# A decoder block on 8 cores: first keys and values of the cross-attention projected during the scan, sixteen-head attention in a new order of its units, new orders of all queues

## The chip, the cores and the metric

The kernel runs on the 8 cores of one Trainium2 chip, two sequences on each core, the same program on all. The metric is the device time in microseconds of the slowest core. Each core has one in-order queue for each of its engines: TensorE (PE, matmuls and transposes), VectorE (DVE), ScalarE (ACT), GpSimd (POOL), and SyncE (SP), which only issues DMAs here. Engines wait for each other by semaphores alone.

## The reference

For each of 16 sequences of 256 tokens of width 128, with a context of 1601 rows of width 128, six stages follow each other, each of the form x = layernorm(x + f(x)). All arithmetic is fp32.

```python
x = _layernorm(x + local_and_latent_attention(x))                  # A
x = _layernorm(x + slot_attention(x, ctx))                         # B: 3 rounds, each ends in a GRU
x = _layernorm(x + experts_attention(x))                           # C, below
x = _layernorm(x + selective_scan(x))                              # D: 16 states for each of 256 channels, step by step
x = _layernorm(x + cross_attention(ctx, latents=x, mask))          # E, below
x = _layernorm(x + experts(x))                                     # F

# C: 16 heads of width 64, 8 experts, 2 of them chosen for each token and head
q, k   = x @ Wq[h], x @ Wk[h]
v      = sum over e of mix_v[t, h, e] * (x @ Wv[e])                # mix_v: the sigmoid of the top two gates
attn   = softmax(q * scale @ k.T) @ v
res    = sum over h, e of mask_o[t, h, e] * (attn[h] @ Wo[e])

# E: 8 heads of width 64, 256 queries, 1601 + 256 keys
kv_in  = concat([_ln(ctx), _ln(x)])
k, v   = split(kv_in @ w_kv)
q      = _ln(x) @ w_q
out    = _ln(softmax(q * scale @ k.T, masked) @ v @ w_out)
```

## The kernel before

Each stage of each sequence is written as one generator for each engine: c_tensor, c_vector, c_scalar and c_pool for C, and so on. The names of the sequences in the orders are p (sequence 0) and q (sequence 1). `weave` joins generators by a string for each engine (TURNS): "p1 q2" is one step of p's generator, then two of q's. So the string alone sets the order of an engine's queue, and an engine waits where the instruction at the head of its queue waits. Other letters are the set-up of weights (s), statistics of the context (m, n), the normalisation of the context, stage H, which fills the rows of kvT (h and k, functions h_tensor and h_scalar), and w, for fillers.

In the order before, sequence 1 leads and sequence 0 follows at a distance of about one stage. Working memory of a sequence is one tensor for each, area0 and area1, of which each stage carves its tiles; PSUM has eight banks, four for each sequence: pc, three banks, or pf in stage E, and the single bank ph.

Stage C works in 16 units of two heads (CU = 16), 8 for each of the two query tiles of 128 tokens (CQ = 8). A unit has scores (PE L1358), a maximum (DVE L1460), an exponential (ACT L1543), transposes (PE L1370) with ScalarE's copy (L1551), the product with the values (PE L1381), its spread to eight experts with their weights (c_prod_vector, DVE L1471, from PSUM), and the sum over heads, done by 8 transposes that accumulate in ph (c_sums, PE L1406; two records in the trace for each fp32 matmul instruction, so 16 for each unit). When a query tile is through, ScalarE copies ph to gT (c_turned_scalar) and PE folds gT with Wo (PE L1389).

The values of C are mixed in eight parts: GpSimd multiplies gates and projections (c_pool, L1590, 128 x 2048 elements), VectorE reduces over the experts (c_v_vector, L1454). Part m of them waits for the reduction of part m-2. The reductions stand in VectorE's queue behind the first seven units, one for each. Ahead of them VectorE picks the top two gates by 12 steps (c_pick, L1431 to L1446). Line 1402 is a matmul of zeros that clears ph ahead of the sums.

The scan of D runs on VectorE; PE spreads its inputs to the partitions (L1622, L1655) and sums its outputs (L1677). Stage E projects keys by parts of 512 rows (e_keys, L1890) and values by tiles of 128 rows (e_values, L1906) for each pair of heads. In its start keys of the first pair go to ph and one bank of pf in turn, chosen by e_room; VectorE copies the first two parts, ScalarE the others.

KEEP_WARM is the number of filler matmuls for each sequence (warm_tensor, L1416): an identity times an identity into ph, which nobody reads. L576 writes X behind the normalisation of a stage; the end of a stage below is the end of its last such write.

Of the kernel before, what the change touches and what calls it, by code (L numbers as in the profile page):

```python
# [7 lines left out]
ACT = mybir.ActivationFunctionType  # L8
# [6 lines left out]
P = 128  # L15
TT = S // P
# [4 lines left out]
KEEP_WARM = (193, 0)  # L21
# [20 lines left out]
    "vector":  # L42
# [22 lines left out]
    "pool":  # L65
        "p2 q2 h1 k3 h2 q8 p8",
}


# [2402 lines left out]
```

## Time and profile before

| | us |
|---|---|
| median of 3 runs | 796.6 |
| lowest and highest run | 796.18, 802.45 |
| profiled execution, slowest core | 800.53 |
| span of that core (core 4), from first to last instruction | 798.6 |
| spans of the other cores | 788.3 to 792.3 |
| PE, DVE, ACT, POOL busy on core 4 | 721.2, 551.1, 372.4, 88.2 |

The time of a run is that of its slowest core, with some 2 us around its span. Ends of the stages on core 4, by VectorE's last write of X:

| stage | sequence 1 | sequence 0 |
|---|---|---|
| B | 220.5 | 277.5 |
| C | 363.8 | 443.1 |
| D | 451.3 | 521.1 |
| E | 775.6 | 760.9 |

The span is cut at these ends in the rows below: to the end of 1/B, of 0/B, of 1/C, of 0/C, of 0/D, of 1/E, and the rest. The clock in these rows is the granted clock of TensorE, as a share of 2.4 GHz.

### The profile page before, as it was taken

The numbers are of one execution on the slowest core, as the hardware profiler recorded it, in microseconds if no ns is written. First come the engines' busy times: TensorE is split into PE (matmuls) and PEld (weight loads), VectorE is DVE, ScalarE is ACT, GpSimd is POOL, SyncE is SP. The second block draws the span as 40 slices with busy tenths as digits, with TensorE's granted clock in tenths as the row PEclk, the third lists the DMA queues.
The fourth block names the chain that finished last, engine by engine and source line by source line (L and its number), as shares of the span: only waits on it lengthen the run. The fifth ranks groups of instructions, "written<-read, shape, count | busy, mean of one in ns | idle before, by whom it ended". The sixth has DMA issues, their size and how long they took to land.

```text
span 798.6 us, 13152 instructions; the slowest of 8 cores (788.3 to 798.6 us)
## 1 busy us (share of the span) xinstructions
PE 721.2 (90%) x5058; PEld 540.6 (68%) x5058; DVE 551.1 (69%) x1249; ACT 372.4 (47%) x927; POOL 88.2 (11%) x55
## 2 busy tenths in 40 slices
PE   2899997999999899998888888999999999998974
PEld 1677676989878788997767555556655666775641
DVE  3977757766679997777888889775454455443287
ACT  0336565665754265433752155144464446447510
POOL 2000202000027428540000000000000000000000
PEclk9969979999999999999999999999999999999975
DMA  6740000000000000000000000000000000000000
GB/s 145 188 120 2 1 1 1 1 1 2 1 1 1 1 1 2 1 1 1 1 1 1 1 0 1 1 1 1 1 2 2 1 1 2 1 1 2 1 2 13
DMA packets 20923, 10.11 MB, mean 13 GB/s; under 512 B 5806, under 2 KB 20604, under 8 KB 20860
## 3 DMA queue, kind: packets, MB, share of 16 engines
q1 hardware_dynamic: 20860, 9.26, 4.7%
q8 instruction: 40, 0.66, 0.3%
q14 instruction: 23, 0.19, 0.1%
HBM read 9.00 MB, written 0.26 MB: 12 GB/s over the span
## 4 chain that ended last, share of the span: by engine, by line
PE 62%; DVE 24%; ACT 7%; issue 5%; DMA 1%; SPq 1%; DVEq 0%; ACTq 0%
PE ps L1958 7%; PE ps L1972 7%; PE ps L1943 6%; PE ps L1406 5%; PE ps L999 4%; PE ps L1008 4%; DVE area L1778 3%; PE ps L1906 3%; ACT area L2165 3%; PE ps L1890 2%; PE ps L1381 2%; DVE area L1471 2%; PE ps L661 2%; PE ps L692 2%; PE ps L1677 2%
## 5 line engine op out<-in xcount | busy, mean ns | idle before, releaser
L2174 ACT ACTIVATE area<-ps 128x512 f32<-128x512 f32 (+1 forms) x128 | 70.6, 569 | 114.9 <-PE ps L1958 114.8
L2072 DVE CUSTOM_DVE_ANT_0 area<-ps,area 128x512 f32<-128x512 f32 (+1 forms) x128 | 82.0, 684 | 60.6 <-PE ps L1943 60.6
L1590 POOL TENSOR_TENSOR area<-area 128x2048 f32<-128x2048 f32 x16 | 71.7, 4501 | 152.7 <-DVE area L1490 119.2
L1958 PEld LDWEIGHTS ps<-ident,area 128*128 128x128 f32 (+1 forms) x480 | 52.6, 140 | 48.4 <-issue 25.4
L1958 PE MATMUL ps<-ident,area 128*128 128x128 f32 (+1 forms) x480 | 74.0, 282 | 5.1 <-ACT area L2165 3.5
L1972 PE MATMUL ps<-area 128*64 128x128 f32 (+1 forms) x960 | 74.0, 282 | 0.2 <-ACT area L2174 0.2
L1943 PE MATMUL ps<-area 64*128 64x512 f32 (+1 forms) x256 | 65.4, 598 | 6.1 <-DVE area L2072 2.7
L1406 PE MATMUL ps<-ident,area 128*128 128x128 f32 x512 | 65.3, 283 | 0.0
L1972 PEld LDWEIGHTS ps<-area 128*64 128x64 f32 (+1 forms) x960 | 50.5, 135 | 19.3 <-issue 18.3
L1406 PEld LDWEIGHTS ps<-ident,area 128*128 128x128 f32 x512 | 61.9, 198 | 1.7 <-issue 1.2
L1543 ACT ACTIVATE c_prob<-ps,area 128x256 f32<-128x256 f32 x64 | 29.7, 470 | 65.2 <-DVE area L1460 63.4
L2165 ACT ACTIVATE area<-area 128x1857 f32<-128x1857 f32 x32 | 58.6, 1835 | 0.8 <-DVE area L2117 0.7
L1471 DVE TENSOR_TENSOR area<-area,ps 128x1024 f32<-128x1024 f32 x32 | 38.6, 1215 | 18.8 <-PE ps L1381 18.7
L1416 PE MATMUL ps<-ident 128*128 128x128 f32 x386 | 50.1, 277 | 0.0
L1416 PEld LDWEIGHTS ps<-ident 128*128 128x128 f32 x386 | 47.2, 192 | 4.2 <-issue 3.5
L1255 ACT ACTIVATE area<-ps,area 128x256 f32<-128x256 f32 (+1 forms) x78 | 36.3, 472 | 26.9 <-DVE area L1201 26.3
L1008 PEld LDWEIGHTS ps<-area 128*128 128x128 f32 (+1 forms) x312 | 39.4, 191 | 3.7 <-DVE area L1193 1.8
L999 PE MATMUL ps<-area 128*128 128x256 f32 (+1 forms) x156 | 39.5, 384 | 2.3 <-DVE area L1210 2.1
L1008 PE MATMUL ps<-area 128*128 128x129 f32 (+1 forms) x312 | 40.9, 276 | 0.3 <-DVE area L1193 0.2
L1201 DVE TENSOR_REDUCE area<-ps 128x2 f32<-128x512 f32 (+1 forms) x42 | 27.2, 650 | 17.4 <-PE ps L999 17.1
L1814 ACT ACTIVATE area<-area,d_A 128x255 f32<-128x255 f32 x64 | 27.0, 496 | 22.2 <-DVE area L1778 20.8
L1454 DVE TENSOR_REDUCE area<-area 128x256 f32<-128x2048 f32 x16 | 36.4, 2278 | 0.8 <-POOL area L1590 0.8
(347 smaller groups left out, 1342.4 us busy)
## 6 DMA issues: line engine op xcount, KB each, us to landing
area<-in_ctx SPq DMA_DIRECT2D x4, 768.0 KB
kvT<-in_L_ffn_Wq SPq DMA_DIRECT2D x1, 512.0 KB, 5.1
kvT<-in_L_ffn_Wk SPq DMA_DIRECT2D x1, 512.0 KB, 6.3
e_wkv<-in_L_xattn_w_kv SPq DMA_DIRECT2D x1, 512.0 KB, 4.1
f_we<-in_L_ffn_We SPq DMA_DIRECT2D x1, 512.0 KB
e_mask<-in_mask_BxS_bf SPq DMA_DIRECT2D x2, 200.1 KB, 7.8
X<-in_x SPq DMA_DIRECT2D x2, 128.0 KB, 3.0
kvT<-in_L_ffn_Wv SPq DMA_DIRECT2D x1, 256.0 KB, 6.1
```

The lines of the kernel that those rows point to most:

```text
L999: o = pe.matmul(B_SCORES[g % 2][0:rows(m), S * (m % 2):S * (m % 2) + S], z.pT[:, P * m:P * m + rows(m)], z.qk, start=True, stop=True)
L1008: o = pe.matmul(pa[:, 1, S * j:S * j + P + 1], z.att[0:rows(m), m % B_RING, P * j:P * j + P], z.pw[0:rows(m), m % B_RING, :], start=m == 0 ...
L1406: m = pe.matmul(ph[:, P * c:P * c + P], z.prod[u % 2][:, r, 2 * c:2 * c + 2, :].rearrange("p e d -> p (e d)"), ident[:, :], start=False, s ...
L1416: pe.matmul(ph[:, S:S + P], ident[:, :], ident[:, :], start=True, stop=True)
L1471: mark(v, "vector", v.tensor_tensor(z.prod[u % 2], over(z.wn[:, u % 2, :, :].unsqueeze(3), [P, 2, CE, CD]), over(pc[:, 2, 0:P].rearrange(" ...
L1590: mark(g, "pool", g.tensor_tensor(z.e[n % 2].rearrange("p (h d e) -> p h d e", h=4, e=CE), over(z.mix[:, i, 4 * j:4 * j + 4, :].unsqueeze( ...
L1943: m = pe.matmul(pf[:, r, 0:hi - lo], SE.qT[64 * r:64 * r + 64, p, P * i:P * i + P], SE.kT[64 * r:64 * r + 64, lo:hi], start=True, stop=True)
L1958: m = pe.transpose(ph[0:erows(t), P * (2 * (t % 2) + r):P * (2 * (t % 2) + r) + P], SE.s[n % 2][:, r, P * t:P * t + erows(t)], ident[:, :])
L1972: m = pe.matmul(pf[64 * r:64 * r + 64, 2, P * i:P * i + P], SE.v[0:erows(t), t, 64 * r:64 * r + 64], SE.pT[g % E_RING][0:erows(t), t % 2, ...
L2072: mark(v, "vector", v.tensor_tensor_reduce(out=z.s[n % 2][:, r, lo:hi], in0=pf[:, r, 0:hi - lo], in1=z.neg[:, lo:hi], scale=1.0, scalar=z. ...
L2165: mark(a, "scalar", a.activation(z.s[n % 2][:, r, :], z.s[n % 2][:, r, :], ACT.Exp, bias=z.nmx[:, n, r:r + 1], accum_out=z.rs[:, n, r:r + ...
L2174: mark(a, "scalar", a.activation(z.pT[g % E_RING][0:q, 0:len(t), :, :].rearrange("p t r q -> p (t r q)"), ph[0:q, 0:2 * P * len(t)], ACT.C ...
```

## The change

KEEP_WARM becomes (0, 0): the 193 fillers are gone. All four TURNS are new; sequence 0 now leads, and both run nearly beside each other from A to the start of E.

In C a unit's place is new: CQ is 4, units go through the first half of the heads for both query tiles and then the second half. The value reductions are spread (C_V_AT) to the units up to the ninth, and products wait for their part at units 0, 2, 8 and 10. Each quarter of the units has its own gT, its own copy by ScalarE and its own folding pass (c_folded), where two passes accumulate for each query tile.

In h_tensor and h_scalar, behind the end of C's folding, three parts of keys and three groups of four value tiles of the first pair of heads are projected (E_EARLY = 3), each into ph and copied by ScalarE ahead of the next. Stage E projects the last part alone at its start. e_room is gone with the copies of keys by VectorE.

```diff
-KEEP_WARM = (193, 0)
+KEEP_WARM = (0, 0)
...
     "pool":
-        "p2 q2 h1 k3 h2 q8 p8",
+        "p2 q2 h1 k1 h2 k2 p6 q3 p1 q1 p1 q4",
...
-        CQ = CU // TT
+        CQ = 4
+        C_V_AT = {1: 2, 2: 3, 4: 4, 5: 5, 7: 6, 8: 7}
...
+        E_EARLY = 3
...
-                    self.gT = Carve(c.at)(TT, 4, P)
+                    late = Carve(c.at)
...
+                    self.gT = [area[seq][:, c.at + 2048:c.at + 2560].rearrange("p (c q) -> p c q", c=4),
+                               self.q[:, 0:2, :].rearrange("p a b -> p (a b)").rearrange("p (c q) -> p c q", c=4), late(4, P), late(4, P)]
...
-                        i, g = divmod(n // 2, 4)
+                        i, g = n // CQ % 2, 2 * (n // 8) + n // 2 % 2
...
-                        if i == 0 and r == 0:
+                        if u in (0, 2, 8, 10):
                             pe.wait_ge(*at(f"C.v{2 * g + 1}"))
...
+                for k in (0, 2, 1):
+                    yield
+                    c_folded(pe, k)
                 yield
                 c_sums(pe, CU - 1)
...
+                yield
+                c_folded(pe, 3).then_inc(*done("tensor", "C.y_p"))
+
+            def c_folded(pe, k):
+
+                i = k % 2
+                pe.wait_ge(*at(f"C.gT{k}"))
+                for c in range(4):
+                    m = pe.matmul(pc[:, 0, P * i:P * i + P], SC_.gT[k][:, c, :], c_woT[:, c, :], start=k < 2 and c == 0, stop=k >= 2 and c == 3)
+                return m
...
                 elif k == 0:
-                    pe.wait_ge(*at("C.gT0"))
+                    pe.wait_ge(*at(f"C.gT{u // CQ - 1}"))
...
-                        if n + 1 < CQ:
+                        if n in C_V_AT:
                             yield
-                            c_v_vector(v, n + 1)
+                            c_v_vector(v, C_V_AT[n])
...
-                        if u == CQ:
+                        if u in (CQ, 2 * CQ, 3 * CQ):
                             yield
-                            c_turned_scalar(a, 0)
+                            c_turned_scalar(a, u // CQ - 1)
...
+                yield
+                pe.wait_ge(*at("C.y_p"))
+                loaded(pe, "e")
+                for c in range(E_EARLY):
+                    lo, hi = E_PARTS[c]
+                    if c:
+                        yield
+                        pe.wait_ge(*at(f"H.v{c - 1}"))
+                    pe.matmul(ph[:, :], e_wkv[:, 0:P], kvT[:, lo:hi], start=True, stop=True).then_inc(*done("tensor", f"H.k_p{c}"))
+                    yield
+                    pe.wait_ge(*at(f"H.k{c}"))
+                    for j, t in enumerate(TC[c]):
+                        m = pe.matmul(ph[:, P * j:P * j + P], kvT[:, P * t:P * t + P], e_wkv[:, 512:512 + P], start=True, stop=True)
+                    m.then_inc(*done("tensor", f"H.v_p{c}"))
...
+                for c in range(E_EARLY):
+                    lo, hi = E_PARTS[c]
+                    yield
+                    a.wait_ge(*at(f"H.k_p{c}"))
+                    mark(a, "scalar", a.activation(SE.kT[:, lo:hi], ph[:, :], ACT.Copy), f"H.k{c}")
+                    yield
+                    a.wait_ge(*at(f"H.v_p{c}"))
+                    mark(a, "scalar", a.activation(SE.v[:, 4 * c:4 * c + 4, :].rearrange("p t n -> p (t n)"), ph[:, :], ACT.Copy), f"H.v{c}")
...
-                e_keys(pe, 0, EP - 1, e_room(EP - 1), ("E.lT", f"E.k0{EP - 3}"))
+                e_keys(pe, 0, EP - 1, ph, ("E.lT", f"H.v{E_EARLY - 1}"))
...
-                for c in range(2):
-                    yield
-                    e_keys_copied(v, "vector", 0, c, e_room(c))
```

The new lines move the others by some tens: the writes of X are L580, the products L1484, the value reductions L1467, the picks L1444 to L1459, the early projections L1892 and L1896, GpSimd's products L1604.

The first place is VectorE's queue where the following sequence ends stage B and the leading one begins the units of C. Before, that is the end of 0/B among units of 1/C (area0 and lnt0 are of sequence 0, area1 of 1):

```order
L1490 TENSOR_TENSOR area1<-area1 128x256
L1143 TENSOR_SCALAR area0<-ps 128x2
L1146 RECIPROCAL area0<-area0 128x2
L1149 TENSOR_TENSOR area0<-ps,area0 128x256
L1454 TENSOR_REDUCE area1<-area1 128x256
L1152 SCALAR_TENSOR_TENSOR area0<-ps,b_bias,area0 128x256
L1155 TENSOR_TENSOR area0<-ps,area0 128x256
L1454 TENSOR_REDUCE area1<-area1 128x256
L1460 TENSOR_REDUCE area1<-ps 128x2 x2
L1158 TENSOR_SCALAR area0<-area0 128x256
L1502 RECIPROCAL area1<-area1 128x2
L1161 TENSOR_TENSOR area0<-area0 128x256
```

Behind the change, the same place, with the end of 1/B among the first units of 0/C:

```order
L1503 TENSOR_TENSOR area0<-area0 128x256
L539 SCALAR_TENSOR_TENSOR lnt1<-lnt1 128x2
L580 TENSOR_SCALAR X1<-res1,lnt1 128x128 x2
L1467 TENSOR_REDUCE area0<-area0 128x256 x2
L1473 TENSOR_REDUCE area0<-ps 128x2 x2
L586 COPY XT1<-ps 128x256
L1515 RECIPROCAL area0<-area0 128x2
L1494 COPY area1<-ps 128x512
L1451 TENSOR_REDUCE area1<-area1 128x64
L1453 TENSOR_TENSOR area1<-area1 128x512
L1455 TENSOR_TENSOR area1<-area1,c_order 128x512
L1457 TENSOR_REDUCE area1<-area1 128x64
```

Before, the gates of sequence 0 were picked at a later time, and the last GRU of 0/B stood among the units of 1/C; now the norm of 1/B and the picks of 1/C stand among the first units of 0/C.

The second place is PE's queue in the scan of the following sequence. Before, that is 0/D, with fillers (L1416) and the start of stage E of sequence 1 (kvT1, e_wkv and e_wq are E's):

```order
L1637 MATMUL ps<-XT0,d_win 128x256 x2
L1890 MATMUL ps<-kvT1,e_wkv 128x512 x2
L1416 MATMUL ps<-ident 128x128 x2
L1642 MATMUL ps<-area0,d_wbc 32x256 x2
L1646 MATMUL ps<-area0,d_wd 128x256 x4
L1416 MATMUL ps<-ident 128x128 x8
L1996 MATMUL ps<-ident,res1 128x128 x2
L1622 MATMUL ps<-d_bc30,d_sel 128x256 x2
L1890 MATMUL ps<-kvT1,e_wkv 128x512
L2005 MATMUL ps<-kvT1,e_wq 128x256 x4
```

Behind the change, the scan of 0/D goes on while 1/C ends and 1/D begins, with early projections of both sequences:

```order
L1669 MATMUL ps<-d_bc30,d_sel 128x256 x2
L1636 MATMUL ps<-d_bc30,d_sel 128x256 x2
L1892 MATMUL ps<-kvT0,e_wkv 128x512
L1892 MATMUL ps<-kvT1,e_wkv 128x512
L1896 MATMUL ps<-e_wkv,kvT0 128x128 x4
L1896 MATMUL ps<-e_wkv,kvT1 128x128 x4
L1669 MATMUL ps<-d_bc30,d_sel 128x256 x2
L1636 MATMUL ps<-d_bc30,d_sel 128x256 x2
L1691 MATMUL ps<-area0,ident 128x512 x2
L1892 MATMUL ps<-kvT1,e_wkv 128x512
L1691 MATMUL ps<-area0,ident 128x512 x2
L1669 MATMUL ps<-d_bc30,d_sel 128x256 x2
```

Where fillers and the start of the leading sequence's stage E stood between the steps of the scan, projections of the first pair of heads of both sequences stand now.

## Rows read from the trace of the kernel before

**Rows 1.** The page: PE busy and granted clock in 40 slices, in tenths.

```profile
PE   2899997999999899998888888999999999998974
...
PEclk9969979999999999999999999999999999999975
```

**Rows 2.** Span and mean granted clock of a core.

```profile
core 3: 788.3 us, clock 0.980
core 4: 798.6 us, clock 0.963
```

**Rows 3.** Busy time by stretch, core 4: us, PE, PEld, DVE, ACT, POOL, PEclk, DMA, GB/s.

```profile
0.00:220.50 220.50, 193.62 (x1211) 158.10 (x1212) 149.34 (x441) 112.27 (x339) 16.51 (x39) 0.95 0.17 42
220.50:277.50 57.00, 50.73 (x362) 44.26 (x360) 50.45 (x64) 22.90 (x62) 31.36 (x7) 1.00 0.01 1
277.50:363.80 86.30, 83.64 (x666) 76.19 (x666) 67.97 (x93) 43.37 (x142) 40.38 (x9) 1.00 0.00 1
363.80:443.10 79.30, 67.80 (x437) 53.25 (x437) 67.98 (x89) 34.80 (x105) 0.00 (x0) 0.96 0.00 1
443.10:521.10 78.00, 69.42 (x375) 44.20 (x374) 66.59 (x123) 27.68 (x59) 0.00 (x0) 0.98 0.00 1
521.10:775.60 254.50, 244.82 (x1988) 159.83 (x1986) 130.24 (x400) 129.83 (x212) 0.00 (x0) 0.99 0.00 1
775.60:798.60 23.00, 11.19 (x25) 4.79 (x24) 18.54 (x44) 1.51 (x8) 0.00 (x0) 0.57 0.04 12
```

**Rows 4.** The same stretches, the fillers (L1416) alone: us, PE, PEld, PEclk, DMA, GB/s.

```profile
0.00:220.50 220.50, 10.09 (x76) 9.96 (x76) 0.95 0.17 42
220.50:277.50 57.00, 19.68 (x156) 18.52 (x156) 1.00 0.01 1
...
443.10:521.10 78.00, 14.50 (x114) 13.66 (x114) 0.98 0.00 1
```

**Rows 5.** VectorE in 247:276: start, duration, engine, line.

```profile
247.47 4.60 DVE L1161 TENSOR_TENSOR area<-area 128x256 f32<-128x256 f32 x1
252.10 0.43 DVE L1165 TENSOR_TENSOR area<-area 128x256 f32<-128x256 f32 x1
...
265.98 2.76 DVE L552 TENSOR_SCALAR lnt<-lnt 128x2 f32<-128x2 f32 x1
...
272.65 3.98 DVE L532 TENSOR_TENSOR lnt<-lnt 128x2 f32<-128x2 f32 x1
```

**Rows 6.** GpSimd in 233:280, idle time before in brackets.

```profile
264.23 4.49 POOL L1590 TENSOR_TENSOR area<-area 128x2048 f32<-128x2048 f32 x1 [3.81 <-DVE area L1454]
```

**Rows 7.** PE and ACT by line and form: count, busy us, mean ns, idle before.

```profile
L1890 PE MATMUL ps<-kvT,e_wkv 128*128 128x512 f32 x48 | 24.8, 608 | 0.0
L1906 PE MATMUL ps<-e_wkv,kvT 128*128 128x128 f32 x224 | 33.5, 292 | 0.0
L1389 PE MATMUL ps<-c_woT,area 128*128 128x128 f32 x32 | 4.0, 277 | 0.0
L1416 PE MATMUL ps<-ident 128*128 128x128 f32 x386 | 50.1, 277 | 0.0
...
L1917 ACT ACTIVATE area<-ps 128x512 f32<-128x512 f32 x6 | 3.6, 594 | 10.8 <-PE ps L1906 10.8
```

**Rows 8.** 300:360, where both sequences are in C: all, then L1406 alone.

```profile
300.00:360.00 60.00, 57.99 (x493) 53.67 (x492) 44.53 (x56) 28.22 (x103) 35.89 (x8) 1.00 0.01 1
...
300.00:360.00 60.00, 27.61 (x224) 26.10 (x224) 1.00 0.01 1
```

**Rows 9.** GpSimd's products and one of VectorE's picks, by line and form.

```profile
L1590 POOL TENSOR_TENSOR area<-area 128x2048 f32<-128x2048 f32 x16 | 71.7, 4501 | 152.7 <-DVE area L1490 119.2 <-DVE area L1454 33.5
...
L1446 DVE TENSOR_TENSOR area<-area 128x512 f32<-128x512 f32 x4 | 2.8, 691 | 0.1
```

**Rows 10.** One matmul in 40:53.5 and the same line in 54:97.

```profile
L661 PE MATMUL ps<-area 128*96 128x512 f32 x2 | 1.9, 1061 | 0.0
...
L661 PE MATMUL ps<-area 128*96 128x512 f32 x26 | 13.3, 592 | 0.0
```

More of the change, by code:

```diff
@@ L1320, in __init__ @@
                     self.prod = [area[seq][:, c.at + 1024 * b:c.at + 1024 * b + 1024].rearrange("p (r e d) -> p r e d", r=2, e=CE) for b in range(2)]
-                    assert c.at + 1024 <= SCRATCH and c.at + 2048 <= top - 2048
+                    assert c.at + 1024 <= SCRATCH and c.at + 2048 + 512 <= top - 2048
+                    self.gT = [area[seq][:, c.at + 2048:c.at + 2560].rearrange("p (c q) -> p c q", c=4),
+                               self.q[:, 0:2, :].rearrange("p a b -> p (a b)").rearrange("p (c q) -> p c q", c=4), late(4, P), late(4, P)]
             SC_ = StageC()
@@ L1362, in c_tensor @@
                         u = n - 1
-                        i, g, r = u // CQ, u % CQ // 2, u % 2
+                        g, r = 2 * (u // 8) + u // 2 % 2, u % 2
                         yield
@@ L1382, in c_tensor @@
                         m.then_inc(*done("tensor", f"C.o_p{u}"))
+                for k in (0, 2, 1):
+                    yield
+                    c_folded(pe, k)
                 yield
                 c_sums(pe, CU - 1)
-                for i in range(TT):
-                    yield
-                    pe.wait_ge(*at(f"C.gT{i}"))
-                    for c in range(4):
-                        m = pe.matmul(pc[:, 0, P * i:P * i + P], z.gT[:, i, c, :], c_woT[:, c, :], start=c == 0, stop=c == 3)
-                m.then_inc(*done("tensor", "C.y_p"))
+                yield
[6 more added lines that the diff above has]
+                return m
             def c_sums(pe, u):
@@ L1552, in c_scalar @@
                         yield
-                        i, h = u // CQ, 4 * (u % CQ // 2) + u % 2
+                        i, h = u // CQ % 2, 8 * (u // 8) + 4 * (u // 2 % 2) + u % 2
                         if u == 0:
@@ L1561, in c_scalar @@
                             mark(a, "scalar", m, f"C.wn{u}" if c == 1 else f"C.wna{u}")
-                        if u == CQ:
+                        if u in (CQ, 2 * CQ, 3 * CQ):
                             yield
-                            c_turned_scalar(a, 0)
+                            c_turned_scalar(a, u // CQ - 1)
                 yield
-                c_turned_scalar(a, 1)
+                c_turned_scalar(a, 3)
                 yield
@@ L1572, in c_turned_scalar @@
                 a.wait_ge(*at(f"C.sum_p{CQ * i + CQ - 1}"))
-                a.wait_ge(*at("C.v7"))
-                mark(a, "scalar", a.activation(SC_.gT[:, i, :, :].rearrange("p c q -> p (c q)"), ph[:, :], ACT.Copy), f"C.gT{i}")
+                if i >= 2:
+                    a.wait_ge(*at("C.v7"))
+                mark(a, "scalar", a.activation(SC_.gT[i].rearrange("p c q -> p (c q)"), ph[:, :], ACT.Copy), f"C.gT{i}")
             def c_pool(g):
@@ L1989, in e_tensor @@
                 yield
-                loaded(pe, "e")
-                for c in range(2):
-                    e_keys(pe, 0, c, e_room(c), ("H.f3",))
-                    yield
                 pe.wait_ge(*at("E.l.x1"))
@@ L1997, in e_tensor @@
                 o.then_inc(*done("tensor", "E.lT_p"))
-                yield
-                e_keys(pe, 0, 2, e_room(2), ("E.k00",))
                 for g in range(2):
@@ L2011, in e_tensor @@
                 for c in range(EG):
-                    yield
-                    e_values(pe, 0, c, e_room(c), (f"E.k0{c + 2}",) if c < 2 else (f"E.v0{c - 2}",))
+                    if c == 0:
+                        yield
+                        e_values(pe, 0, EG - 1, ph, (f"E.k0{EP - 1}",))
                     if c + 1 < EP:
@@ L2088, in e_vector @@
                 yield from moments(v, "E.l", X, 1e-5)
-                for c in range(2):
-                    yield
-                    e_keys_copied(v, "vector", 0, c, e_room(c))
                 yield
@@ L2154, in e_scalar @@
                 mark(a, "scalar", a.activation(kvT[:, SC:KV], pf[:, 0, 0:S], ACT.Identity, scale=e_ln[:, 2:3], bias=e_ln[:, 3:4]), "E.lT")
-                for c in range(2, EP):
-                    yield
-                    e_keys_copied(a, "scalar", 0, c, e_room(c))
-                for c in range(EG):
-                    yield
-                    e_values_copied(a, "scalar", 0, c, e_room(c))
+                yield
+                e_keys_copied(a, "scalar", 0, EP - 1, ph)
+                yield
+                e_values_copied(a, "scalar", 0, EG - 1, ph)
                 for n in range(NU):
```

2 lines of the change are left out of this document (removed), and 72 rows, old and new, of the table TURNS.

## Prediction

> **What bounds the kernel now.** I first read the span and the cores. The profiled execution took 800.53 us around a span of 798.6 us, on core 4; the other cores need 788.3 to 792.3 us, and core 4's mean clock is 0.963 against 0.980 of core 3 [rows 2], lost in the slice from 40 to 60 us above all [rows 1]. The reader should see from it that about 10 us of this execution are one core's early loss of clock, which belongs to no line of the change. The three timed runs have their median at 796.6 us, 3.9 us under it: I make the sum against the span of 798.6 us and take the same difference off at its end.
>
> Next I cut core 4's span at the ends of the stages, the last write of X in each, and asked for the busy times of each piece [rows 3], then for those of the filler matmuls (L1416) in the same pieces [rows 4]. "0/C" is stage C of sequence 0. In 521.1:775.6, where stage E runs, PE is busy 244.82 of 254.50 us: TensorE is the bound there. In 277.5:363.8 (stage C) it is busy 83.64 of 86.30. In 220.5:277.5 it is busy 50.73 of 57.00, but 19.68 us of that are fillers, and in 443.1:521.1 it is 69.42 of 78.00 with 14.50 us of fillers. So in these two pieces the real PE work is 31.1 and 54.9 us, VectorE is busy 50.45 and 66.59 us, and VectorE, with what it waits for, sets the end. From the start to 521.1 us, PE does 465.2 us of work of which 50.1 are fillers: 106 us of PE are empty of useful work, against some 10 us of the 254.5 behind it. Whatever this change gains, it gains by filling the first 521 us better, or by carrying PE work of stage E into them.
>
> Third, what VectorE does in 220.5:277.5 [rows 5]. L1161 takes 4.60 us (and L1168 does like it a little later) where L1165 of the same shape takes 0.43; L552 and L532, on two columns, take 2.76 and 3.98. Each ends with a product of GpSimd (L1590, 4.49 us: it ends at 264.23 + 4.49 = 268.72, L552 at 265.98 + 2.76 = 268.74) [rows 5, 6]. In the same stretch the reductions (L1454) and the products that read PSUM (L1471) keep their times. So a VectorE instruction with both inputs in SBUF that meets this GpSimd product waits for its end, and so does L552 with its one input: these four together lose some 14 us: 4.2 each for the two of 256 columns, and what L552 and L532 take beyond a little.
>
> The Trainium skill (SBUF — State Buffer, section "Who interferes with whom") states the same of two-input instructions: the pair of ports that VectorE and GpSimd share is held for a whole instruction, and the loser blocks. It adds that a tensor_scalar can meet the lock too, which would hold for the writes of X (L576; behind the change L580); no run here shows one beside a GpSimd product. If it holds, two writes in stretch II below are locked, otherwise it would be 4 us less.
>
> **The change part by part.** *Fillers.* 193 matmuls, 386 records, 50.1 us, go away [rows 4, 7]. 34.2 us of them lie in the two pieces where PE does not set the end, 10.1 in the first 220.5 us, and the rest, 5.8, in the two pieces of C. Taking them out gains at most 5.8 us, where PE is full. I put it into the price of a unit below. What they covered is the clock, of which more under the rivals.
>
> *Folding.* Each sequence folds four turned sums of four matmuls instead of two: 16 more c_woT matmuls (two records each, 4.0 us for the 16 of before) +4.0 us, and four more zero matmuls, which I take at no more than half a key projection's 1.03 us each for as many columns, +2 us at the most [rows 7]; in C, on PE. Each of the four more copies of gT (0.59 us of ScalarE, as L1917's) stands between the last sums of one quarter and the first of the next; one head unit lies between, 4 us, so they cost nothing; uncovered, 0.59 us each.
>
> *Keys and values.* A key projection costs 24.8/24 = 1.03 us, a value projection 33.5/112 = 0.30 us [rows 7]. Six and 24 of them move ahead: 6.2 + 7.2 = 13.4 us of PE. But the old order has stage E of the leading sequence under the second scan already: ahead of the last PE instruction of 0/D stand 82 instructions of 1/E, about 25 us by the same rows. The new order has both scans nearly together and only 18 of E, 7.6 us, ahead of the last of 1/D. Together 21.0 against 25: PE has about 4 us more, not less, to do behind the scans. Each early projection goes through the one bank ph, with a copy of ScalarE between it and the next: 12 hand-offs. What is queued behind the waiting projection on PE is the scan's broadcast rows (L1622, now L1636) and the last units of 1/C, for which VectorE waits. In the order other PE work stands between most pairs, so I take nothing; if nothing covered them each would cost the copy, 0.59 us [rows 7], 7 us in all. The copies themselves, and those that VectorE no longer makes of the first two key chunks, go to ScalarE, which is busy 27.68 of 78.00 us in the old scan [rows 3].
>
> *The order.* Sequence 0 leads and both run close together. I sum along the VectorE and PE orders of the changed kernel, with durations of the rows.
>
> I, to the end of 0/B: 220.5 us before. The order puts 6.4 us more PE work, the other sequence's B at its row prices, ahead of this point. 37 us of this piece are without useful PE work (220.5 less 193.6 plus 10.1) [rows 3, 4], so much of it can fall into gaps: it costs 0 to 6.4, and I take 2.5, nearer to nothing, since the gaps are six times the work; a gain is bounded by the 10.1 us of fillers that lay here. **223.**
>
> II, from there to the sixth unit of 1/C (by then 0/C has done seven or eight of its sixteen). Before, 0/B's last GRU ran here beside 1/C. Now 1/B's last writes, 1/C's gate picks and 0/C's products share VectorE: 60.3 us of VectorE work by its rows (14.4 to the first value reduction, 45.9 behind it), 3 us of waits for ScalarE's gates ahead of the first product, and the locks. The GpSimd products of 0/C and then of 1/C run through the whole stretch (eight each, 4.5 us [rows 9]). Against them stand two writes of X (one input, as L552 has), the two-input normalisation behind 1/B, and ten picks of two SBUF inputs between the units of 0/C, 0.7 us each unlocked [rows 9]. Before, four instructions lost 14 us. Here about five meetings, at 3 to 4.5 us each, 20 us with what waits behind; between none and ten times 4.5 it stands nearest to the four of before. **86.** Before, only 0/C waited for what 0/B lost; here 0/C's units queue behind the locked picks on VectorE, PE waits for their products, and ScalarE for PE.
>
> III, the units to the end of 0/C: 17 units of both sequences. In 300:360 the old kernel does 224 of the 16-record transposes, 14 units, in 60 us with PE busy 57.99: 4.1 us of PE a unit, 4.3 of time [rows 8]. The old 1/C wanted all eight value products in its first eight units, so GpSimd was busy 40.38 of 86.30 us there [rows 3]; now they are spread over the units to the ninth. With fillers and products gone from this place I take 4.0 and no gap, and 2 us for the end of the stage. **70.**
>
> IV, to the end of 1/C: 49 us of PE (eight units, the folds, the early projections), 44 of VectorE: **52.** V, to the end of 1/D: VectorE has 73.9 us of work in scan and normalisation; before it needed 78.0 and 79.3 us for 66.6 and 68.0 [rows 3], a factor 1.17; with the two scans interleaved I take 1.12, **83** (bounds 74 and 87). PE has 52 us there.
>
> Sum: 223 + 86 + 70 + 52 + 83 = 514, where before the second scan ended at 521.1: 7 us earlier. Behind it: 277.5 us before (254.5 + 23.0), +4 for the E work, +2 for a start of E with both sequences at the same instruction rather than one ahead, and +2 for clock (between 0 and rival B's 14; I take the low end, since the clock was 0.95 in 0:220.5 although PE was without useful work for 37 us of it [rows 3]). 514 + 285.5 = 799.5, 0.9 us above the span of 798.6; 1.9 us for what lies around the span and 3.9 off give **797.5, as 798 us**.
>
> **The rivals.** A, *the locks do not fall where I put them*: GpSimd's products wait for the reductions before (3.81 us idle ahead of the one in [rows 6]), and if the picks fit into these gaps and the scans interleave as written, 12 of the 20 us and a further 2 in V are gone: **784 us**. For it: L1165 at 252.10 took 0.43 us in just such a gap [rows 5].
>
> B, *the clock*: slower than before. Without fillers PE has 55 us of work in the 86 of II and 52 in the 83 of V. The granted clock of before was 0.95 and better in every piece up to 775.6, and fell to 0.57 where PE had 11.19 us in 23.00 [rows 3]; in the page's slices of 20 us PE at 7 tenths went with a clock of 9 once and of 7 once, 4 with 5, and 2 with 9 at the start [rows 1]. At the lower level (1.2 GHz) a 512-column matmul took 1061 ns against 592 [rows 10], 1.8 times. If half of the 107 us runs so, 43 us are added to PE, and where PE is not the bound two thirds of it is hidden: +14, **812 us**. It decides if the granted clock of II and V together is below about 0.8. The Trainium skill (TensorE: Matmul & The Clock Gate, section "What's actually happening") says that the throttled state is the default and that activity releases it, which speaks against taking fillers out: by that rule B would be the likelier, by the clock of the thin old pieces it is not.
>
> C, *the early projections do nothing but delay*: the 12 hand-offs stand ahead of the scan's rows (L1636, L1669) in PE's one queue; uncovered they cost the 7 us above, **805 us**, and the change has moved work without room for it. Against it: 25 us of the same work stood in the old scan, where PE is busy 69.42 of 78.00 us [rows 3].
>
> **How the numbers follow.** My forecast of 798 (790 to 806) gets 0.46, A 0.28, B 0.18, C 0.08. A measurement of this kernel can tell about 1%, 8 us, from no change: 788.6 and 804.6 are the lines. Faster by more: A's 0.28 and 0.03 of my own, 0.31. Slower: B, half of C, 0.03 of my own, 0.25. The rest, 0.44. The range goes from A less 4 for locks all gone, 780, to B with 2 more, 814; beyond lie about 0.1 on either side.
>
> **What would show it.** The last write of X of the second scan near 514 us; locked instructions of 3 to 4.6 us among the picks (L1453, L1455, L1459) and X writes of sequence 1 while GpSimd multiplies, some five; units of C at 4.0 us of PE; granted clock above 0.9 in both thin stretches; early projections with no idle of PE ahead of the scan's rows; 280 us or more from the end of the scans to the end. It is wrong if the scans end below 500 us (A), if the clock in II or V is below 0.8 (B), or if stage E shrinks, which no row of mine allows.

## The result and the profile after

The changed kernel takes 805.25 us (median of 4 runs, 804.06 to 808.15) where the kernel before takes 797.43 us (4 runs): a ratio of 1.0086, with an interval of 1.0051 to 1.0121. That is 0.9% slower, inside the forecast range of 780 to 814 us, 7 us above the forecast of 798. In some of the runs below the cores of one die ran at a lower clock and longer, most often in warm (3 of 4), order_warm (5 of 6) and all_warm (12 of 14); these runs are left out, and where only one or two remain the table says so.

The time of a run is that of its slowest core, and in one execution a core can be 5 to 10 us longer than the others (before, core 4: 798.6 us, the others 788.3 to 792.3). So the cores' own spans say more than the slowest. First the kernel before, then the changed one: a core, and the medians of the two dies.

```profile
core 5: 788.3 us, clock 0.980
...
die 0 (median of its cores): 789.7 us, clock 0.979
die 1 (median of its cores): 789.0 us, clock 0.978
```

```profile
core 4: 803.0 us, clock 0.937
core 5: 797.9 us, clock 0.941
...
die 0 (median of its cores): 799.8 us, clock 0.939
die 1 (median of its cores): 798.9 us, clock 0.942
```

The middle core has become 10 us slower, and the clock went from 0.98 to 0.94 on nearly every core. The slices of the page, which answer to [rows 1], show where: the clock now falls to 6 to 8 in slices between 220 and 340 us and to 6 and 7 between 460 and 500 us, where it stood at 9 before.

```profile
PE   2999897989873889999999746899999999999973
...
PEclk9999988999986979799999967999999999999985
```

Core 4's span, cut at the ends of my five stretches (0/B, the sixth unit of 1/C, 0/C, 1/C, 1/D) and at the end of 1/E; it answers to [rows 3], with the same columns.

```profile
0.00:221.70 221.70, 189.30 (x1172) 150.91 (x1173) 153.12 (x451) 111.97 (x346) 16.51 (x39) 0.96 0.17 42
221.70:309.40 87.70, 62.92 (x351) 50.51 (x350) 75.06 (x87) 36.88 (x100) 50.99 (x12) 0.83 0.00 1
309.40:387.50 78.10, 76.43 (x605) 69.86 (x605) 50.07 (x72) 36.25 (x129) 20.54 (x5) 0.93 0.00 1
387.50:441.10 53.60, 50.01 (x340) 39.39 (x339) 44.90 (x68) 29.13 (x80) 0.00 (x0) 1.00 0.00 1
441.10:523.00 81.90, 54.54 (x189) 27.05 (x188) 74.22 (x120) 26.48 (x60) 0.00 (x0) 0.85 0.00 1
523.00:779.00 256.00, 247.12 (x2037) 163.27 (x2035) 133.40 (x408) 128.98 (x213) 0.00 (x0) 0.99 0.00 1
779.00:803.00 24.00, 9.93 (x25) 4.34 (x24) 18.56 (x45) 1.51 (x8) 0.00 (x0) 0.71 0.04 11
```

The forecast for these stretches was 223, 86, 70, 52, 83 and 285.5 behind. Four of them are within 2 us. The clock was to stay above 0.9 in both thin stretches, the second and the fifth; it was 0.83 and 0.85. The scans ended at 523.0 us and not near 514. The third stretch is 8 us longer, with PE busy 76.43 of 78.10 us at a clock of 0.93; what lies behind the scan, 256.0 + 24.0 = 280.0, is 5.5 us shorter. VectorE's locked instructions stand where the order put them: the two writes of X in one row, then three picks; beside them GpSimd's products. They answer to [rows 5, 6].

```profile
239.77 8.92 DVE L580 TENSOR_SCALAR X<-res,lnt 128x128 f32<-128x128 f32 x2
...
258.23 2.19 DVE L1453 TENSOR_TENSOR area<-area 128x512 f32<-128x512 f32 x1
...
266.93 4.53 DVE L1444 SCALAR_TENSOR_TENSOR area<-area 128x512 f32<-128x512 f32 x1
...
276.07 3.83 DVE L1453 TENSOR_TENSOR area<-area 128x512 f32<-128x512 f32 x1
```

```profile
239.74 8.87 POOL L1604 TENSOR_TENSOR area<-area 128x2048 f32<-128x2048 f32 x2 [109.56 <-DVE area L1503]
250.97 8.90 POOL L1604 TENSOR_TENSOR area<-area 128x2048 f32<-128x2048 f32 x2 [2.36 <-DVE area L1467]
266.42 4.50 POOL L1604 TENSOR_TENSOR area<-area 128x2048 f32<-128x2048 f32 x1 [6.54 <-DVE area L1467]
```

Without the products the two writes take 0.60 us (measured in the run with the locks out) and a pick 0.69, so 16.7 us are lost: 8.3 + 1.5 + 3.8 + 3.1. PE stands behind the writes and then behind the copy of 1/C's transposed input, 14 us in two rows (the idle time and its releaser in brackets):

```profile
248.75 0.69 PE L1337 MATMUL ps<-ident,X 128*128 128x128 f32 x2 [8.78 <-DVE X L580]
254.66 2.08 PE L1343 MATMUL ps<-c_wgT,XT 128*128 128x256 f32 x4 [5.23 <-DVE XT L586]
```

The early projections hardly wait. Their 12 hand-offs stand in two groups, with 0.3 and 1.0 us of idle time ahead of PE (the last figures):

```profile
L1896 PE MATMUL ps<-e_wkv,kvT 128*128 128x128 f32 x48 | 6.4, 280 | 0.3 <-ACT area L1912 0.3
L1892 PE MATMUL ps<-kvT,e_wkv 128*128 128x512 f32 x12 | 6.1, 606 | 1.0 <-ACT area L1915 1.0
```

### The profile page after: what moved, and what is told of

Its sections match the earlier page's. It is cut to its first block, busy times and chain, and to the rows that moved or that the text cites. A ratio compares the mean times of both kernels' runs of the same rounds, so it can differ in the third digit from the quotient of the medians.

```text
span 803.0 us, 12456 instructions; the slowest of 8 cores (797.8 to 803.0 us)
## 1 busy us (share of the span) xinstructions
PE 692.2 (86%) x4708; PEld 505.3 (63%) x4708; DVE 549.4 (68%) x1245; ACT 372.4 (46%) x935; POOL 88.0 (11%) x55
## 4 chain that ended last, share of the span: by engine, by line
PE 43%; DVE 12%; issue 3%; ACT 3%; DVEq 0%; ACTq 0%
PE ps L2004 7%; PE ps L1990 7%; PE ps L1975 7%; PE ps L1419 5%; DVE area L1792 3%; PE ps L1938 3%; PE ps L1387 2%; PE ps L1922 2%; PE ps L1691 2%; DVE area L1801 1%; PE ps L1376 1%; PE ps L1364 1%; ACT area L2187 1%; PE ps L2242 1%; DVE area L1783 1%
## 5 line engine op out<-in xcount | busy, mean ns | idle before, releaser
L2099 DVE CUSTOM_DVE_ANT_0 area<-ps,area 128x512 f32<-128x512 f32 (+1 forms) x128 | 81.4, 684 | 56.3 <-PE ps L1975 56.3
L1604 POOL TENSOR_TENSOR area<-area 128x2048 f32<-128x2048 f32 x16 | 71.5, 4487 | 155.3 <-DVE area L1503 115.6
L1990 PE MATMUL ps<-ident,area 128*128 128x128 f32 (+1 forms) x480 | 72.2, 281 | 5.9 <-ACT area L2187 3.6
L2004 PE MATMUL ps<-area 128*64 128x128 f32 (+1 forms) x960 | 72.1, 281 | 0.2 <-ACT area L2196 0.2
L1419 PE MATMUL ps<-ident,area 128*128 128x128 f32 x512 | 67.5, 289 | 0.0
L1419 PEld LDWEIGHTS ps<-ident,area 128*128 128x128 f32 x512 | 63.8, 203 | 2.2 <-issue 1.6
L1975 PE MATMUL ps<-area 64*128 64x512 f32 (+1 forms) x256 | 62.8, 588 | 2.4 <-DVE area L2099 1.4
L1484 DVE TENSOR_TENSOR area<-area,ps 128x1024 f32<-128x1024 f32 x32 | 38.8, 1216 | 33.6 <-PE ps L1387 33.5
L1003 PE MATMUL ps<-area 128*128 128x256 f32 (+1 forms) x156 | 41.6, 396 | 4.4 <-DVE area L1214 2.6
L1387 PE MATMUL ps<-area 128*128 128x64 f32 x256 | 34.2, 280 | 4.9 <-ACT area L1564 4.9
L1387 PEld LDWEIGHTS ps<-area 128*128 128x128 f32 x256 | 32.6, 200 | 7.6 <-issue 4.6
L1949 DVE COPY area<-ps 128x512 f32<-128x512 f32 (+2 forms) x30 | 16.2, 556 | 30.0 <-PE ps L1938 29.9
## 6 DMA issues: line engine op xcount, KB each, us to landing
kvT<-in_L_ffn_Wv SPq DMA_DIRECT2D x1, 256.0 KB, 6.2
```

Of the source, the lines that this page charges most:

```text
L1003: o = pe.matmul(B_SCORES[g % 2][0:rows(m), S * (m % 2):S * (m % 2) + S], z.pT[:, P * m:P * m + rows(m)], z.qk, start=True, stop=True)
L1387: m = pe.matmul(pc[:, 2, CD * c:CD * c + CD], ct_[u % 2][:, c, P * j:P * j + P], z.v[:, j, 4 * g + 2 * c + r, :], start=j == 0, stop=j == ...
L1419: m = pe.matmul(ph[:, P * c:P * c + P], z.prod[u % 2][:, r, 2 * c:2 * c + 2, :].rearrange("p e d -> p (e d)"), ident[:, :], start=False, s ...
L1484: mark(v, "vector", v.tensor_tensor(z.prod[u % 2], over(z.wn[:, u % 2, :, :].unsqueeze(3), [P, 2, CE, CD]), over(pc[:, 2, 0:P].rearrange(" ...
L1604: mark(g, "pool", g.tensor_tensor(z.e[n % 2].rearrange("p (h d e) -> p h d e", h=4, e=CE), over(z.mix[:, i, 4 * j:4 * j + 4, :].unsqueeze( ...
L1975: m = pe.matmul(pf[:, r, 0:hi - lo], SE.qT[64 * r:64 * r + 64, p, P * i:P * i + P], SE.kT[64 * r:64 * r + 64, lo:hi], start=True, stop=True)
```

## The experiments

Two theories. **K**: the 10 us are TensorE's clock, which falls where the fillers were. **L**: they are VectorE's locks, and PE's standing behind them. The runs are read by stretches: the end of B in the leading sequence, from there to the end of C in the following one, the rest of the scan, and the time to the last write of X. Each stretch is measured on every core of the profiled execution, and the figure is the median of the cores; such medians need not add up to the median of the spans. The core span is the median over the cores of all runs that are kept. The names in the table are told below.

| kernel | B | both C | scan | rest | core span | ratio to before, interval |
|---|---|---|---|---|---|---|
| before | 213.7 | 219.7 | 78.1 | 275.3 | 788 to 790 | |
| changed | 219.3 | 218.1 | 81.9 | 277.8 | 799.6 | 1.0086, 1.0051 to 1.0121 |
| before_bare | 216.0 | 223.5 | 83.1 | 275.7 | 799.1 | 1.0111, 1.0040 to 1.0183 |
| x_first | 218.9 | 214.4 | 83.5 | 278.2 | 797.2 | 1.0108, 1.0045 to 1.0170 |
| no_locks | 218.0 | 212.7 | 83.3 | 278.6 | 795.5 | 1.0064, 1.0016 to 1.0111 |
| x_and_xT | 219.6 | 212.7 | 83.4 | 278.6 | 795.7 | 1.0045, 0.9998 to 1.0091 |
| warm (one run) | 219.3 | 212.6 | 80.2 | 278.5 | 792.3 | none |
| warm_scan | 219.0 | 218.1 | 81.4 | 278.6 | 800.0 | 1.0111, 1.0076 to 1.0145 |
| warm_b_c | 218.8 | 212.7 | 83.6 | 278.7 | 796.0 | 1.0032, 1.0004 to 1.0060 |
| order_warm (one run; stretches of cores 0 to 3) | 218.0 | 209.6 | 83.4 | 277.8 | 792.0 | none |
| all_warm (two runs; stretches of cores 2 to 7) | 218.0 | 209.7 | 80.4 | 277.8 | 789.2 | 0.9954, 0.9902 to 1.0006 |
| late_kv | 218.4 | 217.6 | 93.8 | 287.6 | 820.1 | 1.0361, 1.0312 to 1.0411 |
| c_halves | 213.5 | 241.0 | 76.7 | 274.4 | 806.0 | 1.0190, 1.0134 to 1.0246 |
| early_old | 214.2 | 219.8 | 83.2 | 275.4 | 794.2 | 1.0062, 1.0025 to 1.0100 |

**The kernel before without its fillers** (before_bare).

```diff
-KEEP_WARM = (193, 0)
+KEEP_WARM = (0, 0)
```

> The kernel before without its 193 fillers, all else in its order. Theory K: the clock falls to half in parts of 220 to 277 and 443 to 521 us, as in the changed kernel, and the time rises by 6 to 10 us: 803 to 807 us. Theory L: these pieces are bound by VectorE and the fillers covered nothing: 795 to 799 us.

It is as slow as the changed kernel: 799.1 us against 799.6 on the middle core, its runs at a median of 805.66 us, in K's range. The stretches that hold the two pieces in which PE does not set the end are these, on core 5 (from the end of 1/B to that of 1/C, and from the end of 0/C to that of 0/D); first the kernel before, then without fillers.

```profile
213.00:356.20 143.20, 134.35 (x1028) 120.42 (x1026) 118.32 (x156) 66.43 (x204) 71.71 (x16) 1.00 0.00 1
...
432.70:510.80 78.10, 69.50 (x376) 44.25 (x375) 66.64 (x124) 27.74 (x59) 0.00 (x0) 0.98 0.00 1
```

```profile
216.90:361.60 144.70, 123.18 (x842) 106.94 (x840) 116.77 (x156) 66.48 (x204) 71.56 (x16) 0.89 0.00 1
...
438.00:520.90 82.90, 63.33 (x260) 34.54 (x260) 66.81 (x124) 27.55 (x59) 0.00 (x0) 0.88 0.00 1
```

In the scan PE has 69.5 us of work with 14.5 us of fillers, and 63.3 without: the 55 us of real work became 63, the clock went from 0.98 to 0.88, and the stretch is 5 us longer although VectorE, which I took for its bound, has the same 66.7 us of work. VectorE's waits for the scan's broadcast rows on PE (L1622) in this stretch show it, before and without fillers (us in total, times, longest):

```profile
DVE area L1769 <- PE ps L1622: 2.4, 3, 1.1
DVE area L1769 <- PE ps L1622: 5.9, 5, 2.3
```

PE's work stands in VectorE's chain even there, and 3.5 of the 5 us are these waits. Of the loss of 9 to 11 us, 5.1 are in the scan, 3.8 in C, 2.4 ahead of the end of B.

**VectorE's order mended** (x_first, no_locks, x_and_xT). As the queue of VectorE shows it, first the writes:

```diff
 L536 TENSOR_TENSOR lnt<-lnt 128x2
+L539 SCALAR_TENSOR_TENSOR lnt<-lnt 128x2
+L580 TENSOR_SCALAR X<-res,lnt 128x128 x2
 L1503 TENSOR_TENSOR area<-area 128x256
-L539 SCALAR_TENSOR_TENSOR lnt<-lnt 128x2
-L580 TENSOR_SCALAR X<-res,lnt 128x128 x2
```

> The changed kernel with one move in VectorE's queue: the last norm steps of 1/B (both writes of X) stand ahead of the last step of 0/C's gates (mix), whose end releases GpSimd. Theory L (locks: the loss lies in VectorE's instructions that wait for a GpSimd product, and in PE standing behind them): the two writes take 0.7 us together instead of 8.9, 1/B ends 8 us earlier, PE's 14 us of idle at the start of 1/C shrink by the same, and 6 to 8 us of it reach the end: 797 to 799 us. Theory K (clock: the loss is TensorE's fallen clock where the fillers were): 1/B ends earlier but the rest stays slow: 803 to 806 us.

> As the run with the writes of X first, and in addition four picks of 1/C (5 to 8) ahead of the value reduction that releases GpSimd's next product, each instead of behind it. Theory L: the 4.5 and 3.8 us of the two locked picks go as well, 4 to 7 us more than with the writes alone: 791 to 795 us. Theory K: as with the writes alone, 803 to 806 us.

The writes come free: 8 us of lock gave 3.7 us in C, and with the picks moved 1.7 more. Four of the five locks are gone; the first pick (L1453) still takes 1.95 us instead of 0.69. On the core span it is 2.4 and 4.1 us, since the scan and the rest take back 2.2 of C's 5.4. By the slowest core x_first, 806.36 us, is at the upper end of K's range and no_locks, 800.58, lies between L's and K's; neither ratio (1.0108 and 1.0064) is clear of the changed kernel's. Where more of the lock's time went is to be seen in no_locks, on core 5: VectorE, then PE.

```profile
238.54 2.29 DVE L1467 TENSOR_REDUCE area<-area 128x256 f32<-128x2048 f32 x1 [4.57 <-POOL area L1604]
242.96 2.29 DVE L1467 TENSOR_REDUCE area<-area 128x256 f32<-128x2048 f32 x1 [2.13 <-POOL area L1604]
```

```profile
246.82 2.07 PE L1343 MATMUL ps<-c_wgT,XT 128*128 128x256 f32 x4 [12.69 <-DVE XT L586]
```

The stall turned into a wait: the reductions wait for GpSimd's first products themselves, and the copy for which PE stands is queued behind them. So the third run moves this copy and that of the gates ahead.

> The kernel with VectorE's locks taken out (no_locks), and in addition the copies of 1/C's transposed input and gates ahead of the first value reduction instead of behind the first two. In no_locks the lock's place was taken by a wait: VectorE stands 4.6 and 2.1 us for GpSimd's first two products, and PE 12.7 us behind the copy that is queued after them. If GpSimd's products are the price (theory L, in its new form), PE's 12.7 us shrink to some 3 and 4 to 8 us reach the end: the middle core's span 788 to 791 us against 795 of no_locks. If it is the clock (theory K), PE's idle is shorter, but a gap elsewhere keeps the clock down, and the span falls by 0 to 3 us: 792 to 795.

It brought nothing (795.7 against 795.5, and C took 212.7 us as without the move), but it doesn't decide about L's new form, since the products' price is still there. On core 3 the copy is done early, but VectorE still waits 2.05 and 2.13 us for the first two products, PE now stands for the probabilities behind them, and the pick that follows the reductions meets the products, which run until 253.57 us:

```profile
248.72 1.12 PE L1376 MATMUL ps<-ident,c_prob 128*128 128x128 f32 x4 [9.47 <-ACT c_prob L1556]
```

```profile
249.48 4.64 DVE L1453 TENSOR_TENSOR area<-area 128x512 f32<-128x512 f32 x1
```

So a lock of 3.9 us (4.64 less 0.69) has come back. What C would take with neither lock nor wait was not run.

**Fillers in the new order** (warm, warm_scan, warm_b_c). Fillers were put where PE was idle: 71 in C (x: sequence 1's bank), 65 in the scan (w), 26 in B.

```diff
-KEEP_WARM = (0, 0)
+KEEP_WARM = (65, 71)
...
                     if n == 0:
-                        pe.wait_ge(*at("H.f3"))
+                        pe.wait_ge(*at(("H.v2", "H.f3")[seq]))
```

> The changed kernel with 136 fillers at the places where PE was idle: 71 on the way from 0/B's end to the first sums of 1/C, 65 in the second scan. Theory K: granted clock 0.95 or more in both stretches, the units of C behind them at full speed, 6 to 9 us less: 796 to 799 us. Theory L: the clock rises too, but PE only waits longer behind VectorE: 803 to 806 us.

> The changed kernel with 65 fillers in the second scan alone, and none in stage C. Theory K in its narrow form (the clock costs where PE's work stands in the chain): the scan is bound by VectorE, so the clock rises there and the time falls by 0 to 3 us: the middle core's span 796 to 799 against 799, and the 8 us that 136 fillers won lie in stage C. In its broad form half the gain is here: 794 to 796.

> The changed kernel with 26 fillers in stage B and the 71 of stage C as in the run with 136, none in the scan. Theory K (clock) by stretches: the end of 0/B 1 to 3 us earlier than the changed kernel's 219.2 us on the middle core; from there to the end of 0/C 158 to 160 us instead of 164; the scan unchanged; the middle core's span 789 to 792. If the gain of the 136 fillers lay in the scan after all, the span stays at 796 or more.

Stage C on core 5 to the end of 0/C, and the scan: the changed kernel, warm, and warm_b_c.

```profile
217.70:382.30 164.60, 138.14 (x951) 119.58 (x951) 125.10 (x157) 73.39 (x229) 71.48 (x16) 0.89 0.00 1
...
435.90:517.80 81.90, 54.53 (x190) 26.98 (x189) 74.20 (x120) 26.53 (x60) 0.00 (x0) 0.85 0.00 1
```

```profile
217.80:377.50 159.70, 144.53 (x1093) 128.57 (x1093) 125.73 (x156) 72.91 (x229) 71.52 (x16) 0.98 0.00 1
...
431.10:511.10 80.00, 64.21 (x319) 39.74 (x317) 74.21 (x120) 26.54 (x60) 0.00 (x0) 0.97 0.00 1
```

```profile
217.60:376.70 159.10, 146.19 (x1093) 130.00 (x1093) 125.85 (x156) 73.00 (x229) 71.57 (x16) 0.97 0.01 1
...
430.30:513.90 83.60, 55.87 (x187) 27.49 (x187) 74.28 (x120) 26.24 (x60) 0.00 (x0) 0.83 0.00 0
```

In C the clock goes from 0.89 to 0.97 and 5 us are won, both times. In the scan 0.85 becomes 0.97, and 65 fillers there win 0.5 us alone (81.4 against 81.9), of which the core span shows nothing (800.0 against 799.6), and 3.4 beside those of C (80.2 against 83.6): less than the 5.1 of the old order. VectorE is fuller in the new scan, 74.2 of 81.9 us against 66.8 of 82.9 in before_bare, which may be why; no run tests it. The 26 fillers of B won 0.5 us and not 1 to 3, and warm_b_c missed its span by 4 us: at 796.0 it stands where I put the case that the scan has the gain, and by stretches both have a part. All 136 fillers together win 7.3 us of span, in the one run of warm that is left (797.71 us, K's range).

**Both together** (order_warm: no_locks with 71 fillers in C; all_warm: with 65 in the scan as well).

> The changed kernel without the five locks (no_locks) and with 71 fillers in stage C, at the places where PE was idle in no_locks, none in the scan. If locks and clock are two costs that add up, 4 us of the one and 5 to 7 us of the other: the middle core's span 788 to 791 against 799.6 of the changed kernel and 795.5 of no_locks. If the locks cost only what the clock loses behind them (one cost seen twice): 792 to 794, as with fillers alone.

> The changed kernel without the five locks, with 71 fillers in stage C and 65 in the second scan. If the parts add up by stretches as the runs so far show them on their middle cores (0/B at 218, 209 to 212 us to the end of 1/C, 80 for the rest of the scan, 278 behind it, 2 to the end): a middle core's span of 786 to 790, the level of the kernel before and 10 us under the changed kernel. If fillers and order stand in for each other, 791 to 793.

C takes 209.6 and 209.7 us: against 218.1, the mended order alone wins 5.4, fillers alone 5.4 to 5.6, both 8.5. Each brings some 3 us of its own and 2 that the other brings too: behind a lock PE stands still, and the clock falls (in C on core 5 0.89 with the locks, 0.92 in no_locks). order_warm's span, 792.0 from one run, is at the edge of what one cost seen twice would give; all_warm's, 789.2 from two runs, is what adding up would give. all_warm is at the level of the kernel before (0.9954, its interval just reaches 1.0006): no version beat it clearly.

**The early projections alone** (late_kv: the changed kernel with them at the start of stage E; early_old: the kernel before with them). Their steps only change place in the orders of TensorE and ScalarE; early_old also takes E_EARLY and its functions from the diff, and leaves out 19 fillers.

> The changed kernel with the early projections of keys and values at the start of stage E of their sequence, instead of behind the scan's start, on TensorE and ScalarE; all else as it is. If they filled gaps of PE (as the change says, and as the forecast had it), 13.4 us of PE work and 12 hand-offs come back behind the scans, less what the scan wins: 8 to 14 us more, the middle core's span 807 to 813 against 799. If they only delayed the scan's rows (rival C): 796 to 800.

> The kernel before with the early projections alone: its own order and its stage C; the three early parts of sequence 1 stand in gaps of PE during the first scan, those of sequence 0 in the second scan in place of 19 of the 193 fillers. By my forecast's step (the old order has 25 us of stage E under the second scan already, so early projections win little) the 6.7 us of sequence 0 come forward and the hand-offs take some back: the middle core's span 783 to 788 against 789 of before. If early projections are the gain that the removed fillers of stage C hide: 775 to 782. If their hand-offs through one bank delay the scan (rival C): 790 or more.

late_kv is 20.5 us slower, where I expected 8 to 14: the scan takes 11.9 us more and the rest 9.8. The projections take 13.6 us on PE, and the hand-offs have nothing to cover them. PE's waits in 480:600 of core 3 have them, 6.9 us:

```profile
PE ps L1895 <- ACT area L1911: 4.1, 6, 0.7
PE ps L1891 <- ACT area L1914: 2.8, 4, 0.7
```

So in the new order early projections are needed, and are covered. They are no gain against the old start of E, which had two banks and two engines for the copies: early_old's span is 794.2, not the 783 to 788 that I expected but in the range set for rival C; the rest behind the scan takes 275.4 us, as before (275.3), and the scan is 5.1 us longer, 83.2. Whether that is the missing 19 fillers (its clock in the scan is 0.94 on core 5, against 0.98) or the hand-offs was not separated.

**Stage C's new form in the old order** (c_halves): CQ = 4, C_V_AT, four gT and c_folded as in the diff; in the orders only the steps of the folds, copies and reductions were put in or moved.

> The kernel before with the new stage C alone: units by halves of the heads, value reductions spread to the ninth unit, four folds; its queues in the old order, fillers and the old start of stage E kept. The extra folds and zeros cost at most 6 us of PE, where it is full; the spread reductions take GpSimd and VectorE off the first units of 1/C. By the rows of before I expect -2 to +4 us: a middle core's span of 786 to 792 against 788. If stage C's new form were itself a gain that the missing fillers hide: below 784. If it were the loss: above 795.

A loss of 21 us in C, with the fillers kept: a span of 806.0 where I expected 786 to 792. On core 5, from the end of 1/B to that of 1/C, and on to that of 0/C:

```profile
212.50:367.50 155.00, 140.58 (x1045) 124.87 (x1044) 115.91 (x153) 67.69 (x207) 71.71 (x16) 0.98 0.01 1
367.50:453.50 86.00, 72.76 (x458) 57.93 (x457) 70.37 (x90) 35.40 (x106) 0.00 (x0) 0.92 0.00 1
```

PE's work is 213.3 us against 199.1 of before, of which the folds and zeros can be 6 at the most; the clock fell from 1.00 to 0.98 and 0.92, and 7 of the 21 us are more idle time of PE. What makes the waits was not separated. By the mark that I had set, above 795, the form would be the loss here. But the old queues were not made for these units, so the run doesn't say that the form is bad, only that by itself it is no gain.

## Why the prediction was right or wrong, point by point

*The sign and size.* I forecast no change (798) and the kernel is 0.9% slower. The time lies in the range, in part by luck: III and the clock were priced too low, stage E too high.

*I, to the end of 0/B:* 223 forecast, 221.7 on core 4. That agreement is chance: core 4 of before was the core that had lost its clock early [rows 2]. On the middle core the piece went from 213.7 to 219.3 us, 5.6 and not 2.5, near the upper bound of 6.4: the gaps took little of the other sequence's work. Missing fillers cost 2.4 us here in before_bare, but 26 put back in the new order win only 0.5 (warm_b_c), so how much of the 5.6 is the clock stays open. The same choice of core took 3.9 us off at the end of my sum that the changed kernel's profiled execution (805.20, its own median) did not have.

*II and the locks:* right in kind, place and number: five meetings at the two writes and three picks, 16.7 us lost where I took 20. That the stretch fits, 87.7 us for 86, is in part luck: without its 20 us for the locks my sum would give 66, and with four of them out the stretch to the same unit's scores takes 82.7 us (no_locks, core 5; 86.5 with them). The Trainium skill (SBUF — State Buffer, section "Who interferes with whom") says that a tensor_scalar can meet the lock, and here the trace agrees: 8.92 us for two writes that take 0.60 when GpSimd rests. L552 in [rows 5], a tensor_scalar on two columns, had shown it in the kernel before. But what I expected of rival A, 12 us of gain if the locks were not there, was over-priced: the run without four of them won 5.4 in C and 4.1 of the span, and VectorE then waits for the same products.

*III:* 70 forecast, 78.1 measured. This is the step that failed. I priced a unit at 4.0 us of PE at full clock and looked for the clock in II and V alone; it was 0.93 in III. With the clock held the same units take 74.4 us (warm, cores 1, 3 and 5), so 3.7 of the 8.1 us are the clock. The rest goes with work that I did not sum: the stretch holds 18 products and sums (144 records of L1387, 288 of L1419) where I took 17 units, and folds and zeros of 0/C that take 4.2 and 2.1 us (L1402, L1415) where I put 2 for the end of the stage.

*IV and V:* 52 and 83 forecast, 53.6 and 81.9 measured. That VectorE bounds the scan held at the forecast's size, but fillers won 0.5 to 3.4 us there, and 5.1 in the old order: the bound is a chain through both engines.

*The clock, +2 us:* mis-sized. In the old order the fillers are worth 9 to 11 us (before_bare), in the new one 5.4 to 5.6 in C and 0.5 to 3.4 in the scan, 7.3 together. Rival B had the mechanism and, at +14, about twice its price; its condition, a clock below 0.8, was not met, but neither was my own sign, above 0.9 (0.83 and 0.85), and B counted nothing in III. I had read the 0.95 of the first 220 us [rows 3] as a sign that PE's gaps cost no clock; but by the forecast's own numbers that piece was no measure for II and V: 183.5 of its 220.5 us are useful PE work, theirs 55 of 86 and 52 of 83. The Trainium skill (TensorE: Matmul & The Clock Gate, section "What's actually happening"), by which activity releases the throttle, was the better guide: the trace agrees with it, 0.89 in C and 0.85 in the scan of core 5 without fillers, 0.97 or more with them.

*Stage E:* +8 forecast behind the scan, +2.5 measured (280.0 against 277.5). PE has 247.1 us of work in E against 244.8, 2.3 more and not 4; the 2 us for the common start and the 2 us for the clock were not there. This over-price hid most of III's miss.

*Early projections and rival C:* that the 12 hand-offs cost nothing was nearly right in the new order, 1.3 us of idle; uncovered they cost 6.9 (late_kv), where I had 7. Rival C did not come there: without the early projections the kernel is 20.5 us slower. In the old order early_old met C's range, and its cause is open.

*The balance.* Against before without fillers the changed kernel's stretches are +3.2, -5.4, -1.2 and +2.1, and its span is the same: the new orders win about 5 us in stage C and pay them in B and in E, and the loss is as large as what the fillers had been worth in the old order. It depends on the way that one counts: with 136 fillers put back the new order is still 2 to 4 us behind (792.3 in one run, against 788 to 790), and these are the orders' own.

## What to carry to other kernels

Work that does nothing for the result can still hold the clock: before taking fillers out, run the kernel before without them, which is a one-line edit and here gave most of the answer. When an engine's lock is taken away, look at what the locked engine needs next: here it needed the product of the very instruction that had locked it, and 8 us of lock were worth 3.7 in their stage and 2.4 in the span. Look also whether the move made a new lock. Make a sum against a core whose clock is like that of the others, and compare spans core by core.

## What the runs showed of the hardware

Two one-input writes of 128 x 128 on VectorE took 8.92 us beside GpSimd's products of two SBUF inputs, 0.60 us without; the reductions and the products from PSUM kept their times beside them. And a stretch in which PE looks full can hold a fallen clock: in III PE is busy 76.43 of 78.10 us, yet the transposes of L1419 took 331 to 582 ns between 324.7 and 329.6 us, and 276 ns, their median, from 330.8 us on. Busy time alone doesn't tell of it; the clock's column does.
